# Edges of the second tile: from TensorE products to a ScalarE write into PSUM, with that tile's other sign made on GpSimd

## The chip, the cores and the metric

One core of a Trainium2 chip runs the whole kernel. The metric is the device time of one execution in microseconds (us), taken as the median of several runs of the same program.

## The reference

Two graph layers over one dense 4096 x 4096 edge matrix `adj` (about 0.4% of it non-zero), each added to its input and normalised over the features. The first layer is what the change touches: attention with H = 8 heads, where node i looks at node j with a score made of two node terms and an edge term.

```python
a_src = jnp.einsum('nhd,hd->nh', h, attn_src)
a_dst = jnp.einsum('nhd,hd->nh', h, attn_dst)
attn = a_src[:, None, :] + a_dst[None, :, :]
attn = attn + adj_matrix[:, :, None] * edge_W[:, 0] + edge_b
attn = jnp.where((adj_matrix > 0)[:, :, None], attn, -jnp.inf)
attn = jnp.where(attn >= 0, attn, ALPHA * attn)
attn = jax.nn.softmax(attn, axis=1)
h_out = jnp.einsum('ijh,jhd->ihd', attn, h).reshape(n, H * D)
```

A projection and a layer norm follow, and then a second, single-head edge softmax with its own weighted sum.

## The kernel before

The destination nodes are cut into 4 blocks of 1024 columns, the source nodes into 32 tiles of 128 rows. A tile of the transposed matrix is 128 x 1024 f32. Two tiles make a **pair**, q = 0 and q = 1, and there are 64 pairs. A pair has 16 **slots**, one for each head and tile, in the order (head 0, q 0), (head 0, q 1), (head 1, q 0) and so on. This is the main stage. A set-up comes before it; the projection and the second layer come behind it and are not touched.

One slot runs through four engines.

- TensorE keeps the score of the slot in PSUM. `z_ps[:, q]` is two banks wide. At a pair's first slot for each tile, `raw_edges` (L533) starts it with 4 times the edges: three bf16 parts of the f32 tile (`upper(adj_in)`, `upper(rest)`, `lower(rest)`), each times `id_4`, four times the identity, over two halves, so six products (L539). Then, for each head, `next_head` (L543, L546) adds the difference of the node rows to the next head in two products. `raw_edges` waits for the tile's parts (`parts_ready`), and its end (`adj_mm`) lets the tile's buffer be loaded again.
- VectorE turns the score into a logit with one instruction over 128 x 1024 (L1007): the larger of the score and a column, minus an entry of `vals`. `vals[:, r]` holds two versions of the tile, for the two signs of a head's edge weight: in the first half "no edge minus edge", in the second 5 times its absolute value. At the start of a pair VectorE also marks, for both tiles of the next pair, where there is no edge (`no_edges`, L902, twice).
- ScalarE takes the exponential (L721), and in slots 10 and 12 makes the second half of `vals` for the two tiles of the next pair (`both_signs`, L696). In the first pair of a block it also copies the sums of the block before out of PSUM, in slots 2 and 9 (`leave`, L715).
- TensorE multiplies the weights with the node features (`gather`, L560), some slots later.

GpSimd prepares the next pair (`prepare`, L456): for both tiles the first half of `vals` (L437), for both tiles the remainders `rest` (L442) and their lower parts (L444), and the features of this pair's two tiles (`hidden`, L449 and L451), which wait until TensorE has used those of the pair before. Once a block it also scales the sums of the block before (L475).

What orders the slots are counts. TensorE starts on slot s when the logits of slot s - 2 are done, as both use the same two banks. VectorE starts on slot s when its two products are done (`z_mm`), and in the first slot of each tile when `both_signs` is done (`abs_ready`, L1002). So at the change of pairs TensorE does two groups of six products, the first behind slot 14, the second behind slot 15 of the pair before.

SyncE loads `adj_in` tiles (L343), each behind `neg_ready` (the first half of `vals` is made) and `adj_mm`.

## Time and profile before

| | us |
|---|---|
| median of 3 runs | 1685.59 (1683.79 to 1685.6) |
| the profiled execution, its own time | 1682.4 |
| its span, first to last instruction | 1680.6 |
| VectorE busy | 1548.6 |
| ScalarE busy | 1490.8 |
| TensorE products busy | 1401.6 |
| GpSimd busy | 902.8 |

The main stage takes the time from about 29 us to 1371 us of the span. Busy times of neighbouring instructions on one engine overlap a little, so how long one instruction holds its engine is read from the distance of two starts and not from its length. In the rows below L is a line of the kernel, PE is TensorE, DVE is VectorE, ACT is ScalarE and POOL is GpSimd. An arrow ahead of an engine's name tells what ended the idle time of the instruction.

### The profile page before, as it was taken

The page shows a single profiled execution, that of the slowest core. Times are in us where ns is not written, and L with a number is a line of the kernel's source. Part 1 is how long each engine was busy: PE and PEld are TensorE (multiplying, and loading weights), DVE is VectorE, ACT ScalarE, POOL GpSimd, SP SyncE. Part 2 cuts the span into 40 slices and gives each one's busy share as a digit, 9 for nine tenths or more (in the row PEclk, how much of TensorE's full clock was granted, in tenths as well). Part 3 has the DMA queues.
Part 4 walks back from the last instruction along what each step waited for, and adds up shares of the span by engine and source line. Part 5 has one row for each costly group of instructions (what it writes and reads, how often), then busy time and mean ns, then how long its engine had stood idle before and what let it go on. Part 6 is the DMA issues. An engine that isn't in the chain of part 4 may idle for free.

```text
span 1680.6 us, 37744 instructions
## 1 busy us (share of the span) xinstructions
PE 1401.6 (83%) x13214; PEld 603.4 (36%) x13278; DVE 1548.6 (92%) x1568; ACT 1490.8 (89%) x1551; POOL 902.8 (54%) x667
## 2 busy tenths in 40 slices
PE   5888888888888888888888888888888884799997
PEld 2222222222222222222222222222222243799997
DVE  7899999999999999999999999999999988677865
ACT  4899999999999999999999999999999985678874
POOL 1666666666666667666666676666666733000000
PEclk8899999999999999999999999999999997899999
DMA  5111111111111211111112111111121101988774
GB/s 174 49 52 51 50 50 50 50 51 52 51 50 51 75 50 50 51 52 51 50 51 75 50 50 51 52 51 50 51 75 50 50 27 50 347 279 312 271 274 147
DMA packets 50528, 148.04 MB, mean 88 GB/s; under 512 B 6784, under 2 KB 15488, under 8 KB 50464
## 3 DMA queue, kind: packets, MB, share of 16 engines
q1 hardware_dynamic: 50464, 147.17, 26.7%
q8 instruction: 42, 0.69, 0.2%
q14 instruction: 22, 0.18, 0.0%
HBM read 144.13 MB, written 2.62 MB: 87 GB/s over the span
## 4 chain that ended last, share of the span: by engine, by line
DVE 37%; PE 36%; issue 24%; DVEq 2%; POOL 1%; DMA 1%; SPq 0%; ACT 0%; POOLq 0%
DVE big L1007 34%; PE ps L667 14%; PE ps L539 10%; PE ps L546 5%; PE ps L560 5%; DVEq L1005 2%; PE ps L612 1%; DMA rows_sb<-rows 1%; DVE fifth L1213 1%; POOL big L494 0%; DVE stat L1222 0%; DVEq L1007 0%; DVE y_sum L1203 0%; DVE big L1200 0%; DVE big L1195 0%
## 5 line engine op out<-in xcount | busy, mean ns | idle before, releaser
L1007 DVE SCALAR_TENSOR_TENSOR big<-ps,low_d,fifth 128x1024 f32<-128x1024 f32 x1024 | 1232.4, 1276 | 32.7 <-PE ps L546 32.2
L721 ACT ACTIVATE big<-big,w_exp 128x1024 f32<-128x1024 f32 x1024 | 1151.8, 1144 | 79.7 <-DVE big L1007 52.1
L560 PE MATMUL ps<-big,h_tile 128*32 128x256 f32 x8192 | 629.5, 391 | 3.6 <-POOL h_tile L451 3.6
L546 PE MATMUL ps<-q_rows,pick_sb 24*128 24x512 bf16 x2048 | 399.6, 387 | 164.5 <-DVE big L1007 159.5
L437 POOL TENSOR_TENSOR fifth<-fifth,adj_in 128x1024 f32<-128x1024 f32 x128 | 325.9, 2566 | 386.9 <-DVE fifth L902 351.7
L546 PEld LDWEIGHTS ps<-q_rows,pick_sb 24*128 24x128 bf16 x2048 | 96.2, 91 | 639.2 <-DVE big L1007 553.8
L560 PEld LDWEIGHTS ps<-big,h_tile 128*32 128x32 f32 x8192 | 175.6, 108 | 230.3 <-issue 190.0
L444 POOL TENSOR_TENSOR rest<-rest 128x1024 bf16<-128x1024 f32 x128 | 243.1, 1899 | 10.0
L442 POOL TENSOR_TENSOR rest<-adj_in 128x1024 f32<-128x1024 f32 x128 | 242.5, 1895 | 0.0
L667 PE MATMUL ps<-fifth,big 128*128 (+1 forms) x2048 | 230.5, 276 | 2.8 <-DVE big L1262 2.8
L667 PEld LDWEIGHTS ps<-fifth,big 128*128 128x128 f32 x2048 | 230.3, 193 | 2.9 <-DVE big L1262 2.9
L857 ACT ACTIVATE big<-agg,stat 128x1024 f32<-128x1024 f32 x128 | 154.3, 1237 | 52.6 <-PE ps L667 41.9
L1262 DVE SCALAR_TENSOR_TENSOR big<-agg,big 128x1024 f32<-128x1024 f32 x128 | 150.9, 1221 | 49.9 <-ACT big L857 49.8
L539 PE MATMUL ps<-rest,id 128*128 128x512 bf16 x512 | 137.1, 389 | 0.0
L696 ACT ACTIVATE fifth<-fifth 128x1024 f32<-128x1024 f32 x130 | 135.4, 1042 | 1.5 <-DVE fifth L944 1.5
L539 PE MATMUL ps<-adj_in,id 128*128 128x512 bf16 x192 | 64.9, 392 | 58.9 <-DVE big L1007 53.9
L449 POOL TENSOR_TENSOR h_tile<-hid,f_all 128x128 f32 (+1 forms) x128 | 51.7, 404 | 79.5 <-PE ps L560 79.5
L902 DVE TENSOR_SCALAR fifth<-adj_in 128x1024 f32<-128x1024 f32 x130 | 83.4, 682 | 6.0 <-DMA adj_in<-adjT 5.6
L539 PEld LDWEIGHTS ps<-rest,id 128*128 128x128 bf16 x512 | 49.2, 96 | 67.1 <-issue 1.1
L539 PEld LDWEIGHTS ps<-adj_in,id 128*128 128x128 bf16 x256 | 14.6, 97 | 76.9 <-issue 65.7
L612 PE MATMUL ps<-fuse_c,agg 128*128 128x256 f32 x128 | 32.1, 414 | 9.1 <-POOL agg L491 6.2
L494 POOL TENSOR_TENSOR big<-fifth,rows_sb 128x512 f32<-128x512 f32 x8 | 10.3, 1289 | 44.0 <-DVE fifth L1213 44.0
(136 smaller groups left out, 293.0 us busy)
## 6 DMA issues: line engine op xcount, KB each, us to landing
adj_in<-adjT SPq DMA_DIRECT2D x128, 512.0 KB, 4.0
agg<-adjT SPq DMA_DIRECT2D x128, 512.0 KB, 5.0
z_wide<-z_inv_rows SPq DMA_DIRECT2D x32, 128.0 KB, 4.7
big<-xT SPq DMA_DIRECT2D x4, 512.0 KB, 5.8
adj_in<-x SPq DMA_DIRECT2D x4, 512.0 KB, 4.2
out<-big SPq DMA_DIRECT2D x8, 256.0 KB, 5.9
big<-pick SPq DMA_DIRECT2D x1, 512.0 KB, 7.9
q_rows<-big SPq DMA_DIRECT2D x24, 16.0 KB
```

What stands on the lines that cost most here:

```text
L437: nc.gpsimd.tensor_tensor(vals[:, r, 0:IB], vals[:, r, IB:2 * IB], adj_in[:, r, :], ALU.subtract).then_inc(neg_ready, 1)
L442: nc.gpsimd.tensor_tensor(rest[:, q, :], adj_in[:, r, :], upper(adj_in[:, r, :]), ALU.subtract).then_inc(rest_ready, 1)
L444: nc.gpsimd.tensor_tensor(lower(rest[:, q, :]), rest[:, q, :], upper(rest[:, q, :]), ALU.subtract).then_inc(parts_ready, 1)
L539: last = nc.tensor.matmul(z_ps[:, q, b, :], id_4[:, :], part[:, b * HALF:(b + 1) * HALF], start=n == 0, stop=n == 2, skip_group_check=True)
L546: last = nc.tensor.matmul(z_ps[:, q, b, :], pick_sb[b * HP:b * HP + QT, h, :], q_rows[b * HP:b * HP + QT, ib * IB + b * HALF:ib * IB + (b ...
L560: last = nc.tensor.matmul(acc[c * HP:(c + 1) * HP, g, b, half * QUART:(half + 1) * QUART], h_tile[:, q, g * HG + c, :], weights[:, q, g * ...
L667: last = nc.tensor.matmul(sums1(s, t), e_all[:, q % ES, t * P:(t + 1) * P], fifth[:, bass.ds(jt * XW, F + 1)], start=start and t % 2 == 0, ...
L696: nc.scalar.activation(vals[:, r, IB:2 * IB], vals[:, r, 0:IB], ACT.Abs, scale=1.0 / ALPHA).then_inc(abs_ready, 1)
L721: nc.scalar.activation(weights[:, q, h, :], weights[:, q, h, :], ACT.Exp, scale=w_exp[:, h:h + 1]).then_inc(weight_ready, 1)
L857: nc.scalar.activation(e_all[:, q % ES, :], ring[:, q, :], ACT.Exp, scale=stat[:, 4, bass.ds(jt, 1)], bias=stat[:, 5, 0:1]).then_inc(e_raw, 1)
L1007: nc.vector.scalar_tensor_tensor(out=weights[:, q, h, :], in0=z_ps[:, q, :, :].rearrange("p b n -> p (b n)"), scalar=low_d[:, bass.ds((jt ...
L1262: nc.vector.scalar_tensor_tensor(out=e_all[:, q % ES, :], in0=ring[:, q, :], scalar=0.0, in1=e_all[:, q % ES, :], op0=ALU.not_equal, op1=A ...
```

## The change

For the tile q = 1 of each pair, ScalarE writes 4 times the edges into `z_ps[:, 1]` itself (`raw_b`), ahead of the exponential of the last slot of the pair before and behind the wait for that slot's logits. TensorE's `raw_edges` does q = 0 only, and waits at slot 1 for `raw_copied`. `rest` has one tile in place of two. ScalarE's `both_signs` does q = 0 only, after slot 11. The second half of `vals` of q = 1 is made by GpSimd in two steps, 5 times the tile (`fives`) and its sum with the mark of no edge. GpSimd's list has another order. VectorE waits at slot 1 for that sum (`signs_b_ready`), and in the set-up it makes the parts of one tile only.

```diff
@@ SyncE
-                    sp.wait_ge(adj_mm, kk * AHEAD + r + 1)
+                    sp.wait_ge((adj_mm, raw_copied)[r % 2], kk * AHEAD + r + 1)
@@ GpSimd
+            nc.gpsimd.memset(five_col[:, :], 1.0 / ALPHA).then_inc(zeroed, 1)
...
-            def adj_parts(k, r, q):
-                pool.wait_ge(adj_mm, AHEAD - 1 + k)
-                nc.gpsimd.tensor_tensor(rest[:, q, :], adj_in[:, r, :], upper(adj_in[:, r, :]), ALU.subtract).then_inc(rest_ready, 1)
-                pool.wait_ge(rest_ready, k + 1)
-                nc.gpsimd.tensor_tensor(lower(rest[:, q, :]), rest[:, q, :], upper(rest[:, q, :]), ALU.subtract).then_inc(parts_ready, 1)
...
             def prepare(kp, jj, r):
-                for q in range(2):
-                    no_edge_minus(kp * 2 + 2 + q, (r + 2 + q) % AHEAD)
-                adj_parts(kp * 2 + 2, (r + 2) % AHEAD, 0)
-                for q in range(2):
-                    hidden(kp * 2 + q, jj * 2 + q, q)
-                adj_parts(kp * 2 + 3, (r + 3) % AHEAD, 1)
+                nxt = (r + 2) % AHEAD
+                no_edge_minus(kp * 2 + 2, nxt)
+                pool.wait_ge(no_edge_ready, kp * 2 + 4)
+                pool.wait_ge(signs_b_ready, kp + 1)
+                nc.gpsimd.tensor_tensor(fives[:, :], adj_in[:, nxt + 1, :], five_col[:, 0:1].to_broadcast([P, IB]), ALU.mult).then_inc(fives_ready, 1)
+                no_edge_minus(kp * 2 + 3, nxt + 1)
+                hidden(kp * 2, jj * 2, 0)
+                pool.wait_ge(adj_mm, AHEAD + kp * 2 + 2)
+                nc.gpsimd.tensor_tensor(rest[:, :], adj_in[:, nxt, :], upper(adj_in[:, nxt, :]), ALU.subtract).then_inc(rest_ready, 1)
+                hidden(kp * 2 + 1, jj * 2 + 1, 1)
+                pool.wait_ge(rest_ready, kp + 2)
+                nc.gpsimd.tensor_tensor(lower(rest[:, :]), rest[:, :], upper(rest[:, :]), ALU.subtract).then_inc(parts_ready, 1)
+                pool.wait_ge(fives_ready, kp + 1)
+                nc.gpsimd.tensor_tensor(vals[:, nxt + 1, IB:2 * IB], vals[:, nxt + 1, IB:2 * IB], fives[:, :], ALU.add).then_inc(signs_b_ready, 1)
@@ TensorE, a pair's slot s
-                    if h == 0:
-                        raw_edges(kp, m, q, r + q)
+                    if s == 0:
+                        raw_edges(kp, m, r)
+                    if s == 1:
+                        pe.wait_ge(raw_copied, AHEAD + kp * 2 + 2)
                     next_head(ib, q, h)
@@ ScalarE
+            def raw_b(m, r):
+                act.wait_ge(adj_arrived[r], m * 16 + 16)
+                nc.scalar.activation(z_ps[:, 1, :, :].rearrange("p b n -> p (b n)"), adj_in[:, r, :], ACT.Identity, scale=4.0).then_inc(raw_copied, 2)
...
                     act.wait_ge(score_ready, SC0 + kp * SLOTS + s + 1)
+                    if s == SLOTS - 1 and not last:
+                        raw_b(m + (r + 2) // AHEAD, (r + 3) % AHEAD)
                     nc.scalar.activation(weights[:, q, h, :], weights[:, q, h, :], ACT.Exp, scale=w_exp[:, h:h + 1]).then_inc(weight_ready, 1)
...
-                    if s in (10, 12):
-                        q = (s - 10) // 2
-                        both_signs(kp * 2 + 2 + q, (r + 2 + q) % AHEAD)
+                    if s == 11:
+                        both_signs(kp * 2 + 2, (r + 2) % AHEAD)
@@ VectorE
-            nc.vector.tensor_tensor(rest[:, 1, :], adj_in[:, 1, :], upper(adj_in[:, 1, :]), ALU.subtract).then_inc(rest_ready, 1)
             first_minus(1)
-            first_parts(1)
...
-                    if h == 0:
-                        dve.wait_ge(abs_ready, k + 1)
+                    if first and h == 0:
+                        dve.wait_ge(abs_ready, q + 1)
+                    elif s == 0:
+                        dve.wait_ge(abs_ready, kp + 2)
+                    elif s == 1:
+                        dve.wait_ge(signs_b_ready, kp + 1)
```

ScalarE's loops are also unrolled by two pairs, so that the last pair can leave out the write for a pair that does not exist.

## Rows read from the trace of the kernel before

**Rows 1.** The page: busy time by engine, the chain by line, the costliest group.
```profile
PE 1401.6 (83%) x13214; PEld 603.4 (36%) x13278; DVE 1548.6 (92%) x1568; ACT 1490.8 (89%) x1551; POOL 902.8 (54%) x667
DVE big L1007 34%; PE ps L667 14%; PE ps L539 10%; PE ps L546 5%; PE ps L560 5%; DVEq L1005 2%; PE ps L612 1%; DMA rows_sb<-rows 1%; DVE fifth L1213 1%; POOL big L494 0%; DVE stat L1222 0%; DVEq L1007 0%; DVE y_sum L1203 0%; DVE big L1200 0%; DVE big L1195 0%
L1007 DVE SCALAR_TENSOR_TENSOR big<-ps,low_d,fifth 128x1024 f32<-128x1024 f32 x1024 | 1232.4, 1276 | 32.7 <-PE ps L546 32.2
```

**Rows 2.** The waits: who waited for whom, us in total, times, longest.
```profile
DVE big L1007 <- PE ps L546: 32.2, 65, 3.6
```

**Rows 3.** Timeline of VectorE around one change of pairs: start, length, instructions.
```profile
465.80 8.43 DVE L1007 SCALAR_TENSOR_TENSOR big<-ps,low_d,fifth 128x1024 f32<-128x1024 f32 x7
474.14 1.28 DVE L902 TENSOR_SCALAR fifth<-adj_in 128x1024 f32<-128x1024 f32 x2
475.34 1.28 DVE L1007 SCALAR_TENSOR_TENSOR big<-ps,low_d,fifth 128x1024 f32<-128x1024 f32 x1
...
477.06 16.78 DVE L1007 SCALAR_TENSOR_TENSOR big<-ps,low_d,fifth 128x1024 f32<-128x1024 f32 x14 [0.44 <-PE ps L546]
```

**Rows 4.** Timeline of TensorE around the same change of pairs.
```profile
473.40 0.39 PE L539 MATMUL ps<-adj_in,id 128*128 128x512 bf16 x1 [0.86 <-DVE big L1007]
...
474.63 0.39 PE L546 MATMUL ps<-q_rows,pick_sb 24*128 24x512 bf16 x2
...
476.41 0.39 PE L546 MATMUL ps<-q_rows,pick_sb 24*128 24x512 bf16 x2
...
478.40 0.39 PE L546 MATMUL ps<-q_rows,pick_sb 24*128 24x512 bf16 x2 [0.15 <-DVE big L1007]
```

**Rows 5.** Timeline of ScalarE ahead of and over the same change of pairs.
```profile
469.35 1.04 ACT L696 ACTIVATE fifth<-fifth 128x1024 f32<-128x1024 f32 x1
470.30 2.17 ACT L721 ACTIVATE big<-big,w_exp 128x1024 f32<-128x1024 f32 x2
472.38 1.04 ACT L696 ACTIVATE fifth<-fifth 128x1024 f32<-128x1024 f32 x1
473.33 4.48 ACT L721 ACTIVATE big<-big,w_exp 128x1024 f32<-128x1024 f32 x4
```

**Rows 6.** Groups by line and form: busy us, mean ns of one, idle before.
```profile
L696 ACT ACTIVATE fifth<-fifth 128x1024 f32<-128x1024 f32 x130 | 135.4, 1042 | 1.5 <-DVE fifth L944 1.5
L857 ACT ACTIVATE big<-agg,stat 128x1024 f32<-128x1024 f32 x128 | 154.3, 1237 | 52.6 <-PE ps L667 41.9 <-DVE stat L1255 10.6
L715 ACT COPY agg<-ps 128x512 f32 x12 | 6.3, 577 | 0.0
L475 POOL TENSOR_TENSOR agg<-agg,z_wide 128x1024 f32 x6 | 14.2, 2381 | 0.0
L949 DVE TENSOR_TENSOR rest<-rest 128x1024 bf16<-128x1024 f32 x2 | 2.7, 1357 | 0.0
```

**Rows 7.** Timeline of GpSimd over the pair that begins there.
```profile
474.90 2.77 POOL L437 TENSOR_TENSOR fifth<-fifth,adj_in 128x1024 f32<-128x1024 f32 x1 [5.72 <-DVE fifth L902]
...
477.62 2.38 POOL L437 TENSOR_TENSOR fifth<-fifth,adj_in 128x1024 f32<-128x1024 f32 x1
...
485.63 0.40 POOL L449 TENSOR_TENSOR h_tile<-hid,f_all 128x128 f32 x1 [1.30 <-PE ps L560]
...
486.12 1.89 POOL L442 TENSOR_TENSOR rest<-adj_in 128x1024 f32<-128x1024 f32 x1
488.10 1.90 POOL L444 TENSOR_TENSOR rest<-rest 128x1024 bf16<-128x1024 f32 x1
```

**Rows 8.** Windows: length, busy us (count) by engine, granted clock, DMA.
```profile
380.00:1370.00 990.00, 828.27 (x8126) 247.82 (x8174) 970.20 (x860) 941.01 (x868) 659.48 (x482) 1.00 0.18 54
46.00:50.00 4.00, 3.92 (x28) 0.84 (x28) 1.88 (x2) 0.83 (x1) 3.92 (x4) 0.50 0.00 0
```

**Rows 9.** Timeline of VectorE in the first pair, first and last of six waits.
```profile
47.85 1.28 DVE L1007 SCALAR_TENSOR_TENSOR big<-ps,low_d,fifth 128x1024 f32<-128x1024 f32 x1 [3.63 <-PE ps L546]
...
56.71 1.28 DVE L1007 SCALAR_TENSOR_TENSOR big<-ps,low_d,fifth 128x1024 f32<-128x1024 f32 x1 [0.53 <-PE ps L546]
```

More of the change, by code:

```diff
@@ L122, in gnn_kernel @@
         id_4 = sb("id_4", [P, P], BF16)
-        rest = sb("rest", [P, 2, IB])
+        rest = sb("rest", [P, IB])
+        fives = sb("fives", [P, IB])
         pick_sb = sb("pick_sb", [QB, H, P], BF16)
@@ L208, in gnn_kernel @@
         parts_ready = sem("parts_ready")
+        raw_copied = sem("raw_copied")
+        fives_ready = sem("fives_ready")
+        signs_b_ready = sem("signs_b_ready")
         id_ready = sem("id_ready")
@@ L391, in _ @@
                 sp.wait_ge(neg_ready, STEPS + r + 1)
-                sp.wait_ge(adj_mm, STEPS + r + 1)
+                sp.wait_ge((adj_mm, raw_copied)[r % 2], STEPS + r + 1)
                 sp.dma_start(adj_in[:, r, :].rearrange("p (t f) -> p t f", f=F), x[r * IB:(r + 1) * IB, :].rearrange("(t p) f -> p t f", p=P)).then_inc(adj_arrived[r], 16)
@@ L527, in largest_d, with raw_edges @@
             def largest_d():
-                pe.wait_ge(zeroed, 5)
+                pe.wait_ge(zeroed, 6)
                 pe.wait_ge(d_diag_ready, 1)
                 nc.tensor.matmul(ps[:, 0, 0:H], ones[:, :], top_diag[:, :], start=True, stop=True).then_inc(d_top_mm, 1)
-            def raw_edges(kp, m, q, r):
+            def raw_edges(kp, m, r):
                 pe.wait_ge(adj_arrived[r], m * 16 + 16)
-                pe.wait_ge(parts_ready, kp * 2 + q + 1)
-                for n, part in enumerate((upper(adj_in[:, r, :]), upper(rest[:, q, :]), lower(rest[:, q, :]))):
+                pe.wait_ge(parts_ready, kp + 1)
+                for n, part in enumerate((upper(adj_in[:, r, :]), upper(rest[:, :]), lower(rest[:, :]))):
                     for b in range(NH):
-                        last = nc.tensor.matmul(z_ps[:, q, b, :], id_4[:, :], part[:, b * HALF:(b + 1) * HALF], start=n == 0, stop=n == 2,
+                        last = nc.tensor.matmul(z_ps[:, 0, b, :], id_4[:, :], part[:, b * HALF:(b + 1) * HALF], start=n == 0, stop=n == 2,
                                                 skip_group_check=True)
-                last.then_inc(adj_mm, 1)
+                last.then_inc(adj_mm, 2)
             def next_head(ib, q, h):
@@ L707, in _ @@
                     nc.scalar.copy(pick_sb[:, :, :], pick_in[0:QB]).then_inc(id_ready, 1)
-            for r in range(2):
-                both_signs(r, r)
+            both_signs(0, 0)
+            raw_b(0, 1)
+            both_signs(1, 1)
             def leave(ib, g):
@@ L715, in leave, with pair @@
                     nc.scalar.copy(agg[:, g, bass.ds(ib * IB + b * HALF, HALF)], acc[:, g, b, :]).then_inc(agg_ready[g], 1)
-            def pair(ib, kp, r, previous=False, first=False):
+            def pair(ib, kp, m, r, previous=False, first=False, last=False):
                 for s in range(SLOTS):
@@ L728, in pair, with two_pairs @@
                         leave(ib - 1, 1)
-                    if s in (10, 12):
-                        q = (s - 10) // 2
-                        both_signs(kp * 2 + 2 + q, (r + 2 + q) % AHEAD)
-            def block_weights(ib, previous):
-                kp = ib * PAIRS
-                pair(ib, kp, 0, previous, not previous)
-                pair(ib, kp + 1, 2)
-                with act.Fori(1, PAIRS // 2) as jj:
-                    pair(ib, kp + jj * 2, 0)
-                    pair(ib, kp + jj * 2 + 1, 2)
-            block_weights(0, False)
-            with act.Fori(1, NB) as ib:
-                block_weights(ib, True)
+                    if s == 11:
+                        both_signs(kp * 2 + 2, (r + 2) % AHEAD)
+            def two_pairs(ib, jj, previous=False, first=False, last=False):
+                kp, m = ib * PAIRS + jj * 2, ib * (PAIRS // 2) + jj
+                pair(ib, kp, m, 0, previous, first)
+                pair(ib, kp + 1, m, 2, last=last)
+            two_pairs(0, 0, first=True)
+            with act.Fori(1, PAIRS // 2) as jj:
+                two_pairs(0, jj)
+            with act.Fori(1, NB - 1) as ib:
+                two_pairs(ib, 0, previous=True)
+                with act.Fori(1, PAIRS // 2) as jj:
+                    two_pairs(ib, jj)
+            two_pairs(NB - 1, 0, previous=True)
+            with act.Fori(1, PAIRS // 2 - 1) as jj:
+                two_pairs(NB - 1, jj)
+            two_pairs(NB - 1, PAIRS // 2 - 1, last=True)
             leave(NB - 1, 0)
@@ L930, in _ @@
             no_edges(0, 0)
-            nc.vector.tensor_tensor(rest[:, 0, :], adj_in[:, 0, :], upper(adj_in[:, 0, :]), ALU.subtract).then_inc(rest_ready, 1)
+            nc.vector.tensor_tensor(rest[:, :], adj_in[:, 0, :], upper(adj_in[:, 0, :]), ALU.subtract).then_inc(rest_ready, 1)
             dve.wait_ge(q_summed, QC)
@@ L1032, in _ @@
                     two_pairs(ib, jj)
-            dve.wait_ge(abs_ready, STEPS + 2)
-            dve.wait_ge(parts_ready, STEPS + 2)
+            dve.wait_ge(abs_ready, STEPS // 2 + 2)
+            dve.wait_ge(signs_b_ready, STEPS // 2 + 1)
             def check(n, z, tmp):
```

19 lines of the change are left out of this document (11 added, 8 removed).

## The prediction

> **What bounds the kernel now.** I read the page first. VectorE is busy for 92% of the span, and in the chain its logits (L1007) hold 34%, but TensorE's six-product groups (L539) hold 10%, although TensorE is less busy than VectorE or ScalarE [rows 1]. A chain that leaves the busiest engine for a less busy one says that the busiest engine waits there at regular places. The waits say how much: VectorE waited for `next_head` 65 times, 32.2 us in all [rows 2]. Six of these waits lie in the first pair, where TensorE still has half its clock (3.63 us the first, 0.53 us the last, about 6.1 us together) [rows 9, 8]. The other 26.1 us are 59 waits of 0.44 us, about one to a pair. The timelines say where: in slot 1.
>
> Times at that change of pairs: the last logits of the old pair end at 465.80 + 8.43 = 474.23; call this moment T. VectorE marks two tiles and starts slot 0 at T + 1.11. Its next 14 slots start (16.78 - 1.28) / 13 = 1.19 us apart, so slot 1 could start at T + 2.30. It starts at 477.06, T + 2.83, and the row names `next_head` [rows 3]. TensorE explains it: the products of slot 0 start at 474.63 and those of slot 1 at 476.41; the 1.78 us between them are the second group of six products behind the products of slot 0 [rows 4]. So VectorE loses 0.53 us here: 0.44 us idle, and 0.08 us by which neighbouring instructions otherwise overlap (1.276 long, 1.19 apart). Elsewhere in a pair it runs without gaps.
>
> **The change part by part.**
>
> TensorE loses one group of six products in each pair. With that alone the slot-1 products could run directly behind those of slot 0. VectorE would gain 0.53 us a pair, as far as nothing else is late in slot 1.
>
> What takes its place is the ScalarE write. Its time of start comes from ScalarE's backlog. Today `both_signs` holds ScalarE for 0.95 us (469.35 to 470.30) and an exponential for 1.04 us (two from 470.30 to 472.38) [rows 5]. Slots come 1.19 us apart, so one `both_signs` makes the next exponential 0.95 + 1.04 - 1.19 = 0.80 us late (plus 0.04 us that it needs in any case), and each slot after it gives 0.15 us back. Today, with two of them, the exponential of slot 15 starts as the third of the group at 473.33, at 475.41, T + 1.18. With one, after slot 11, exponentials 12, 13 and 14 start 0.84, 0.69 and 0.54 us late, and the write, first in slot 15, starts at T + 0.39.
>
> The write's length: no row shows ScalarE writing 128 x 1024 into PSUM. The nearest is L696, the same size and engine, constant scale, SBUF to SBUF: 1.04 us. The upper bound is L857 with a scale and a bias from memory, 1.24 us; below, a copy of half the size out of PSUM takes 0.58 us, which leaves no room much under 0.9 us for the whole [rows 6]. I take 1.04: the write ends at T + 1.43. TensorE starts 0.06 us after what it waited for (478.40 against the end of slot 1's logits at 477.06 + 1.28), and VectorE starts 0.65 us after the start of the two products (476.41 to 477.06) [rows 3, 4]. So slot 1 can start at T + 1.43 + 0.71 = T + 2.14; VectorE itself is there at T + 2.30. The wait is gone with 0.16 us to spare. At 0.9 us it is gone too; at 1.24 us slot 1 is ready at T + 2.34, and 0.04 us a pair stay.
>
> The exponential of slot 15 then starts behind the write, at about T + 1.34, and that of slot 0 is needed only at T + 1.11 + 1.28 = T + 2.39, so ScalarE is level again. It does 16 exponentials, one `both_signs` and one write, 16 x 1.04 + 2 x 0.95 = 18.5 us, in a pair of 15 x 1.19 + 2.39 = 20.3 us. The cover is there, but it is a cover: in three pairs `leave` comes in slot 9, two copies of 0.58 us [rows 6], and makes the write some 0.6 us later. There slot 1 keeps about today's wait.
>
> GpSimd loses two instructions of the second tile's parts (1.9 us each) and gains `fives` and the sum. Bounds for these: 1.89 us (L442, a narrow second operand) [rows 7] and 2.38 us (L475, two f32 tiles) [rows 6]; I take 2.38. From its start at T + 0.67: 2.77, 2.38, 2.38 [rows 7], first `hidden` 0.5 (485.63 to 486.12), `rest` 2.0 (486.12 to 488.10); the second `hidden` waits for TensorE as today, until 485.63, T + 11.4, or half a microsecond sooner; then 0.5, 2.0 and 2.4 [rows 7]. It ends near T + 16. VectorE needs the sum in slot 1 of the next pair, at T + 22.6. Cost nothing, with over 6 us in hand. TensorE needs the first tile's parts at about T + 19.5 and has them by T + 14.
>
> Here a rule weighs against the change. The row: the first L437 takes 2.77 us and the second 2.38 [rows 7]; the first starts while VectorE's second `no_edges` runs. The Trainium skill, SBUF — State Buffer, section Who interferes with whom, says: a copying or scaling instruction of VectorE in a two-port mode and a GpSimd instruction lock each other out, and whoever comes first goes on to its end. The row agrees: GpSimd came second and is 0.39 us longer.
>
> What this case shows of it is a delay of GpSimd, not of VectorE. The list ends 4 us ahead of the next `no_edges` (T + 20.2), except where the two L475 of a block (2 x 2.38 us) are appended, three times; there they may touch, under 1 us in all. If the list came late in every pair, that is rival E.
>
> VectorE itself: the same instructions and the same count of waits. In the set-up it loses two instructions, about 1.36 us each at most (L949) [rows 6]; I count nothing for them, as TensorE's first products are late there for other reasons, and up to 2.5 us if they were on the path. The first pair gains otherwise: the features that TensorE waits for there come behind two L437, `fives` and no longer two parts, so 2 x 1.9 - 2.38 = 1.4 us earlier, and slot 1 comes earlier too. I take 2 us, between 0 and 4. SyncE's queue: the second tile of a pair is free for loading earlier than today (the write ends before `adj_mm` did), and what it waits for otherwise, L437, comes 2.4 us later in a list that has a whole pair of lead. Nothing.
>
> Sum: 60 pairs x (0.44 + 0.08) = 31 us, plus 2 in the first pair: 33 us. **What is late next** is VectorE itself; but in slot 0 TensorE's products (474.63) allow a start at 475.28, and VectorE starts at 475.34 [rows 3, 4]: 0.06 us in hand, so no further gain could be had there.
>
> The profiled execution took 1682.4 us, 1.8 us more than its span, and 1649.4 after the change by this sum. The median of the runs lies 3.2 us above it, so I forecast 1652.6 us.
>
> **The rivals.**
>
> A, the write is late, but not too late. Each 0.1 us beyond the 0.16 us in hand costs 6 us. With 1.24 us of length and 0.1 us more backlog, slot 1 keeps 0.14 us: 1661; with 0.3 us kept, 1671. For it: the margin is small beside a sum of 2.14 us. Against: each of its steps but the length comes from a row of the very place.
>
> B, no change: the gap is filled by another wait in slot 0 or 1, as the 0.06 us in hand at slot 0 are little. For it to eat 0.5 us a pair, products that this change leaves alone would have to come 0.5 us later. 1680 to 1690.
>
> C, slower, since the wait for ScalarE takes the place of the one removed. It decides at a write that ends at T + 2.12 (today's T + 2.83 less 0.71), a length of 1.73 us; at 2.0 us each pair loses 0.27 us, 17 us in all: 1703. No ScalarE row of this size is over 1.24 us, and Exp and Abs follow each other today without a gap [rows 5].
>
> D, slower, by TensorE's clock. It is granted in full (1.00, 2.4 GHz) through the main stage with products busy 828 of 990 us, and half (0.50, 1.2 GHz) at 46 to 50 us, where they were busy 3.92 of 4 us [rows 8]. The second group goes, some 1.4 us of 17.4 us busy in a pair, which leaves 79%. At half the clock a pair would take about 1.6 times its 20.3 us, 12 us more; in one pair of twenty that is 36 us, and 1689. TensorE: Matmul & The Clock Gate in the Trainium skill, section Part 1: The HAM clock gate, lets the clock fall after idleness, which speaks for D. The row speaks against it: a stage with idle time at each slot was granted the full clock throughout.
>
> E, slower, by GpSimd's port: the list ends later than T + 20.2, 4 us beyond the sum above, and an instruction of 2.38 us stands ahead of `no_edges`; in each pair that is up to 152 us, 1800. For it: the two new instructions are not in the trace. Against: both bounds are, and to be 4 us late both would have to take twice the upper one.
>
> **How the numbers follow.** Forecast 0.78, A 0.12, B 0.04, C, D and E 0.02 each. Within 0.2% (3.4 us) a measurement of this kernel cannot tell a change from none. Faster: forecast and A, 0.90. Same: B, 0.04. Slower: C, D and E, 0.06. The range: all favourable ends (4 us in the first pair, 0.05 us of slot 0 in every other pair, runs like the profiled one) give 1646; at the other end half of A, 1668.
>
> **What would show it.** The row of L1007 shows idle time for `next_head` near 5 us in place of 32; slot 1 starts 1.19 us after slot 0; pairs take 20.3 us in place of 20.8. The write takes 1.0 to 1.1 us and starts 0.4 us after slot 15's logits; GpSimd's sum ends 4 us ahead of the next `no_edges`; the granted clock stays 1.00. I would be wrong if TensorE's slot-1 products show ScalarE as their releaser and VectorE a wait behind them, if L902 grows, or if the clock falls.

## The result, and the profile after

The kernel after takes 1675.96 us, median of its runs (1668.49 to 1685.29 us), against 1684.55 us before on the same chips: a ratio of 0.9947 (95% interval 0.9929 to 0.9965). That is a gain of 8.6 us where 33 us were forecast. A run more than 1.5% above the fastest of its kernel is left out of the ratios; here it is one of 19, at 1702.64 us. The profiled execution took 1670.07 us, 1.8 us more than its span.

The page of the kernel after, lines that answer to [rows 1], with the granted clock by slices of the span and the groups of the new instructions:

```profile
PE 1363.4 (82%) x12894; PEld 575.2 (34%) x12894; DVE 1544.2 (93%) x1566; ACT 1497.3 (90%) x1551; POOL 927.5 (56%) x668
...
PEclk8899999889999997999999979999999797899999
...
DVE big L1034 33%; PE ps L678 14%; PE ps L569 6%; PE ps L555 4%; ACT big L741 3%; DVEq L1032 2%; ACT ps L712 1%; DVE fifth L927 1%; PE ps L623 1%; DVE fifth L1240 1%; DVEq L1034 0%; SPq L326 0%; PE ps L519 0%; PE ps L548 0%; POOL big L503 0%
L1034 DVE SCALAR_TENSOR_TENSOR big<-ps,low_d,fifth 128x1024 f32<-128x1024 f32 x1024 | 1231.0, 1275 | 23.8 <-PE ps L555 23.6
...
L471 POOL TENSOR_TENSOR fifth<-fifth,fives 128x1024 f32<-128x1024 f32 x64 | 152.3, 2380 | 0.0
...
L462 POOL TENSOR_TENSOR fives<-adj_in,five_col 128x1024 f32<-128x1024 f32 x64 | 121.1, 1892 | 0.0
...
L712 ACT ACTIVATE ps<-adj_in 128x1024 f32<-128x1024 f32 x64 | 64.4, 1007 | 6.1 <-DVE big L1034 6.1
```

The logits are L1034 now, `next_head` L555, the products of the edges L548, the ScalarE write L712. The six-product groups were 10% of the chain and are gone from its head (L548, 0%). But VectorE still waits 23.6 us for `next_head`, where about 5 were expected (4.2 us of it in the first pair, 15.0 in the four stretches of half clock shown below), and the clock line, nine tenths and more of full speed over most of the span, has dips to 7 and 8 in the middle.

VectorE's timeline around an ordinary change of pairs of the kernel after (columns as in [rows 3]):

```profile
365.72 1.28 DVE L927 TENSOR_SCALAR fifth<-adj_in 128x1024 f32<-128x1024 f32 x2
366.92 19.15 DVE L1034 SCALAR_TENSOR_TENSOR big<-ps,low_d,fifth 128x1024 f32<-128x1024 f32 x16
```

The sixteen slots of a pair now run in one stretch, (19.15 - 1.28) / 15 = 1.19 us apart, slot 1 among them. The 0.44 us of [rows 3] are gone; most pairs take 20.28 us, where 20.8 was the usual length before.

ScalarE and TensorE around another change of pairs, T = 319.65 us:

```profile
315.97 1.04 ACT L707 ACTIVATE fifth<-fifth 128x1024 f32<-128x1024 f32 x1
316.92 3.21 ACT L741 ACTIVATE big<-big,w_exp 128x1024 f32<-128x1024 f32 x3
320.04 1.01 ACT L712 ACTIVATE ps<-adj_in 128x1024 f32<-128x1024 f32 x1
```

```profile
318.51 0.62 PE L548 MATMUL ps<-adj_in,id 128*128 128x512 bf16 x2 [0.55 <-DVE big L1034]
318.98 1.06 PE L548 MATMUL ps<-rest,id 128*128 128x512 bf16 x4
319.97 0.39 PE L555 MATMUL ps<-q_rows,pick_sb 24*128 24x512 bf16 x2
321.19 0.39 PE L555 MATMUL ps<-q_rows,pick_sb 24*128 24x512 bf16 x2 [0.83 <-ACT ps L712]
321.51 0.64 PE L569 MATMUL ps<-big,h_tile 128*32 128x256 f32 x8
322.10 0.39 PE L555 MATMUL ps<-q_rows,pick_sb 24*128 24x512 bf16 x2
322.42 0.64 PE L569 MATMUL ps<-big,h_tile 128*32 128x256 f32 x8
323.29 0.49 PE L555 MATMUL ps<-q_rows,pick_sb 24*128 24x512 bf16 x2 [0.23 <-DVE big L1034]
323.71 1.08 PE L569 MATMUL ps<-big,h_tile 128*32 128x256 f32 x8
```

The write starts at T + 0.39 and takes 1.01 us, and the products of slot 1 follow at 321.19, early enough for VectorE. Between the products of slot 0 and of slot 1 TensorE now stands for 0.83 us (at most changes 0.55 to 0.67); before, it ran the second group there, without a gap from 474.63 to the products of slot 1 at 476.41 [rows 4]. And at 323.3, T + 3.8, its rows change: the eight products of a gather take 1.08 us in place of 0.64. The clock has fallen.

Windows of the kernel after (columns as in [rows 8]):

```profile
70.00:323.00 253.00, 204.09 (x2072) 59.13 (x2068) 253.00 (x226) 247.23 (x226) 172.56 (x122) 1.00 0.15 52
323.50:343.90 20.40, 20.40 (x138) 4.46 (x136) 16.15 (x13) 16.23 (x15) 10.83 (x9) 0.50 0.06 20
344.00:634.00 290.00, 232.76 (x2354) 67.29 (x2352) 289.33 (x259) 281.89 (x260) 199.29 (x142) 1.00 0.18 57
634.10:654.50 20.40, 20.40 (x138) 4.49 (x138) 16.37 (x13) 16.12 (x15) 15.63 (x11) 0.50 0.05 20
```

Over the main stage the clock is 1.00 (2.4 GHz), as before, but for four stretches of 20.5 us at 0.50 (1.2 GHz), which begin at 323.5, 634.1, 965.2 and 1296.3 us, each at T + 3.7 to T + 3.9 of a change of pairs. In such a stretch VectorE waits in most slots:

```profile
333.25 1.28 DVE L1034 SCALAR_TENSOR_TENSOR big<-ps,low_d,fifth 128x1024 f32<-128x1024 f32 x1 [0.27 <-PE ps L555]
334.80 1.28 DVE L1034 SCALAR_TENSOR_TENSOR big<-ps,low_d,fifth 128x1024 f32<-128x1024 f32 x1 [0.27 <-PE ps L555]
```

A slot takes 1.55 us there in place of 1.19, and the pair 25.88 us in place of 20.28. So the profiled execution holds 4 x 5.6 = 22.4 us of half clock, and without them it would be 1670.07 - 22.4 = 1647.7 us; the forecast for it was 1649.4. The runs differ by how often the clock falls: one fall is 10.2 us of lost clock in 1668, 0.006 of the mean, and the compared runs go from 1668.49 us at a mean clock of 0.959 to 1685.29 us at 0.938. The median stands 28 us above the 1647.7, five falls. The run of 1702.64 us had a mean clock of 0.919; by its time and by its clock alike that is an estimated ten falls.

### The profile page after: what moved, and what is told of

Same layout as the page of the kernel before. It is cut to its first block, busy times and chain, and to the rows that moved or that the text cites. A ratio compares the mean times of both kernels' runs of the same rounds, so it can differ in the third digit from the quotient of the medians.

```text
span 1668.3 us, 37133 instructions
## 1 busy us (share of the span) xinstructions
PE 1363.4 (82%) x12894; PEld 575.2 (34%) x12894; DVE 1544.2 (93%) x1566; ACT 1497.3 (90%) x1551; POOL 927.5 (56%) x668
## 4 chain that ended last, share of the span: by engine, by line
DVE 37%; issue 28%; PE 25%; ACT 5%; DVEq 3%; SPq 1%; POOL 1%; DMA 0%; ACTq 0%; POOLq 0%
DVE big L1034 33%; PE ps L678 14%; PE ps L569 6%; PE ps L555 4%; ACT big L741 3%; DVEq L1032 2%; ACT ps L712 1%; DVE fifth L927 1%; PE ps L623 1%; DVE fifth L1240 1%; DVEq L1034 0%; SPq L326 0%; PE ps L519 0%; PE ps L548 0%; POOL big L503 0%
## 5 line engine op out<-in xcount | busy, mean ns | idle before, releaser
L1034 DVE SCALAR_TENSOR_TENSOR big<-ps,low_d,fifth 128x1024 f32<-128x1024 f32 x1024 | 1231.0, 1275 | 23.8 <-PE ps L555 23.6
L569 PE MATMUL ps<-big,h_tile 128*32 128x256 f32 x8192 | 654.2, 405 | 1.6 <-POOL h_tile L451 1.6
L555 PE MATMUL ps<-q_rows,pick_sb 24*128 24x512 bf16 x2048 | 410.8, 398 | 209.4 <-DVE big L1034 161.3
L555 PEld LDWEIGHTS ps<-q_rows,pick_sb 24*128 24x128 bf16 x2048 | 97.0, 91 | 694.2 <-DVE big L1034 572.5
L471 POOL TENSOR_TENSOR fifth<-fifth,fives 128x1024 f32<-128x1024 f32 x64 | 152.3, 2380 | 0.0
L469 POOL TENSOR_TENSOR rest<-rest 128x1024 bf16<-128x1024 f32 x64 | 121.5, 1899 | 0.0
L462 POOL TENSOR_TENSOR fives<-adj_in,five_col 128x1024 f32<-128x1024 f32 x64 | 121.1, 1892 | 0.0
L466 POOL TENSOR_TENSOR rest<-adj_in 128x1024 f32<-128x1024 f32 x64 | 121.1, 1892 | 0.0
L548 PE MATMUL ps<-adj_in,id 128*128 128x512 bf16 x128 | 40.0, 393 | 42.2 <-DVE big L1034 37.2
L712 ACT ACTIVATE ps<-adj_in 128x1024 f32<-128x1024 f32 x64 | 64.4, 1007 | 6.1 <-DVE big L1034 6.1
L707 ACT ACTIVATE fifth<-fifth 128x1024 f32<-128x1024 f32 x66 | 68.8, 1042 | 0.3 <-DVE fifth L969 0.3
L548 PE MATMUL ps<-rest,id 128*128 128x512 bf16 x256 | 69.0, 391 | 0.0
```

The costliest lines, as they stand in the source:

```text
L462: nc.gpsimd.tensor_tensor(fives[:, :], adj_in[:, nxt + 1, :], five_col[:, 0:1].to_broadcast([P, IB]), ALU.mult).then_inc(fives_ready, 1)
L466: nc.gpsimd.tensor_tensor(rest[:, :], adj_in[:, nxt, :], upper(adj_in[:, nxt, :]), ALU.subtract).then_inc(rest_ready, 1)
L469: nc.gpsimd.tensor_tensor(lower(rest[:, :]), rest[:, :], upper(rest[:, :]), ALU.subtract).then_inc(parts_ready, 1)
L471: nc.gpsimd.tensor_tensor(vals[:, nxt + 1, IB:2 * IB], vals[:, nxt + 1, IB:2 * IB], fives[:, :], ALU.add).then_inc(signs_b_ready, 1)
L555: last = nc.tensor.matmul(z_ps[:, q, b, :], pick_sb[b * HP:b * HP + QT, h, :], q_rows[b * HP:b * HP + QT, ib * IB + b * HALF:ib * IB + (b ...
L569: last = nc.tensor.matmul(acc[c * HP:(c + 1) * HP, g, b, half * QUART:(half + 1) * QUART], h_tile[:, q, g * HG + c, :], weights[:, q, g * ...
```

## The experiments

The question is why the clock falls, and why only behind some changes of pairs. The first theory, G in the expectations, was that TensorE's idle time around the change of pairs does it. Its rivals were T (the theory, not the moment T of a change of pairs), that TensorE has fewer products in all, and W, that the write of ScalarE into PSUM has to do with it. Later runs weigh G2 (a fall follows a stretch that lacks about a slot's worth of products, wherever in the pair it lies), P (the falls in the first pairs of a block have another cause), B (the fall comes with an event in the 14th pair of a block) and R (the length of a pair decides which changes are followed by a fall).

**spread.** The kernel after with the gathers of slots 1 to 8 one slot earlier, so that slot 0 has products too, and one gather each of slots 13 and 14 one slot later:

```diff
-LATE = {s: (s - 1,) for s in range(1, 9)}
-EARLY = {9: (0,), 10: (1,), 11: (2,), 12: (3,), 13: (4, 5), 14: (6, 7)}
+LATE = {s: (s,) for s in range(8)}
+EARLY = {9: (0,), 10: (1,), 11: (2,), 12: (3,), 13: (4,), 14: (5, 6), 15: (7,)}
...
```

> The changed kernel with the same products in another order: each group-1 gather one slot earlier (the first now in slot 0, behind that slot's two products), and one group-0 gather moved from slot 14 to slot 15. Theory G (the clock falls because TensorE stands idle around the change of pairs, ahead of and behind the one group of six products that is left): the granted clock stays 1.00 from 70 us to the end of the main stage, no pair over 21 us, profile 1668 - 22 = 1646 us, runs within 3 us of each other. Theory T (it falls because there are fewer products in all) and theory W (it falls because ScalarE writes into PSUM): four falls or more of some 5.6 us each, 1668 to 1685 us.

It took 1806.4 us, a ratio of 1.0722 (1.0707 to 1.0737). The main stage, and TensorE in the middle of a pair:

```profile
70.00:1490.00 1420.00, 1242.01 (x10282) 315.93 (x10340) 1291.82 (x1124) 1254.17 (x1135) 882.61 (x627) 0.80 0.15 49
```

```profile
497.46 0.39 PE L555 MATMUL ps<-q_rows,pick_sb 24*128 24x512 bf16 x2 [0.23 <-DVE big L1034]
498.65 0.39 PE L555 MATMUL ps<-q_rows,pick_sb 24*128 24x512 bf16 x2 [0.80 <-DVE big L1034]
498.97 0.64 PE L569 MATMUL ps<-big,h_tile 128*32 128x256 f32 x8
499.84 0.60 PE L555 MATMUL ps<-q_rows,pick_sb 24*128 24x512 bf16 x2 [0.23 <-DVE big L1034]
```

The expectation by G, no falls, missed. There is none left at a change of pairs, but nearly every pair now has one at T + 11.7 to T + 14.5, 63 in all. The edit had only moved the hole: slot 8 has no gather any more, TensorE stands 0.80 us behind its two products, and a slot later it runs at half clock. The change of pairs is nothing special then: falls come in the middle of a pair too, behind a hole of about the same size. Here the slots ahead of it have 0.23 us of idle time each; at the change of pairs of the kernel after, the slots ahead of slot 15 follow each other without a gap.

**zero_gap** and **zero_else.** The kernel after with three products by a weight of zero added to a sum in PSUM, which they leave as it is; in zero_gap in slot 0, where the second group stood, in zero_else in slots 3, 5 and 7. The first pair of each block has none.

```diff
...
+            def zero_products(n):
+                for b in range(n):
+                    nc.tensor.matmul(acc[:, 0, b % NH, :], id_0[0:QB, :], pick_sb[:, 0:4, :].rearrange("p h n -> p (h n)"), start=False, stop=True, skip_group_check=True)
...
+                    if s in {0: 3} and not start:
+                        zero_products({0: 3}[s])
```

> The changed kernel with three products by zero weights more in slot 0 of each pair but the first of a block, added to the sums, which they leave as they are: they stand behind slot 0's two products, where TensorE waits 0.83 us for ScalarE. G: no fall in the main stage, 1646 to 1648 us. T: no fall either, if three products are enough (half of the group that went). W: four falls or more, 1668 to 1685 us.

> The same three products by zero weights in each pair, but one each in slots 3, 5 and 7, into idle pieces of 0.23 us, with the idle stretch of slot 0 as it was. G: the clock falls as in the changed kernel, four or more times, 1668 to 1685 us. T: no fall, 1646 to 1648 us, the same as with the three products in slot 0.

zero_gap took 1652.2 us (1649.12 to 1660.25), a ratio of 0.9817 (0.9791 to 0.9843); zero_else 1688 to 1696 us, 1.0039 (1.0015 to 1.0064), and in a fourth run, not in the ratio, 1718.68. Both are some us above what G expected of them. Their main stages, zero_gap first:

```profile
70.00:1340.00 1270.00, 1049.88 (x10459) 307.29 (x10517) 1266.11 (x1126) 1238.10 (x1135) 884.72 (x627) 0.99 0.16 54
```

```profile
70.00:1380.00 1310.00, 1107.38 (x10485) 317.87 (x10545) 1273.93 (x1127) 1242.08 (x1135) 888.63 (x630) 0.95 0.16 53
```

The same number of products, 36 to 44 us apart. In zero_gap one fall is left, at 1015 us, 3.9 us into a first pair of a block, which has no zero products. In zero_else there are seven in the main stage, all at T + 3.7 to T + 4.4. T falls: it is not how many products there are but where. This is how the gap looks when it is filled (TensorE, zero_gap, the same place as above):

```profile
320.05 0.39 PE L557 MATMUL ps<-q_rows,pick_sb 24*128 24x512 bf16 x2
320.37 0.82 PE L580 MATMUL ps<-pick_sb,id 56*128 56x512 bf16 x3
321.26 0.39 PE L557 MATMUL ps<-q_rows,pick_sb 24*128 24x512 bf16 x2
```

The products end as the write does, so they cost VectorE nothing.

**pe_only.** The kernel before with TensorE's second group left out and nothing in its place, so that the second tile's edges are missing from its logits.

```diff
...
-                    if h == 0:
+                    if s == 0:
                         raw_edges(kp, m, q, r + q)
...
+                    if s == 1:
+                        pe.wait_ge(parts_ready, kp * 2 + 2)
```

> The kernel before with the second group of six products left out and nothing in its place (the second tile's edges are missing from its scores; ScalarE and GpSimd do what they did before). G: pairs take 20.3 us as in the changed kernel, and the clock falls too, at least four times, as the idle stretch behind slot 0's products is there without any write: 1668 to 1690 us. W: no fall, 1648 to 1652 us. If pairs stayed at 20.8 us, the wait in slot 1 had another cause than the six products.

It took 1822 to 1840 us, a ratio of 1.0868 (1.0823 to 1.0913), far over the 1668 to 1690 that G expected. The pairs without a fall take 20.28 us, as after the change. But the clock falls behind most changes of pairs, at T + 3.4 to T + 5.3. That is read from the profiled execution, which at 1870.86 us was the longest and is not in the ratio: it has 46 falls and 0.72 over the main stage. The other three have a mean clock of 0.78 to 0.80 over the whole span, where the kernel before has 0.98. TensorE ahead of one of the falls:

```profile
752.47 0.39 PE L539 MATMUL ps<-adj_in,id 128*128 128x512 bf16 x1 [0.78 <-DVE big L1011]
...
754.70 0.64 PE L562 MATMUL ps<-big,h_tile 128*32 128x256 f32 x8 [0.40 <-ACT big L725]
755.82 0.39 PE L546 MATMUL ps<-q_rows,pick_sb 24*128 24x512 bf16 x2 [0.48 <-DVE big L1011]
...
757.46 1.08 PE L562 MATMUL ps<-big,h_tile 128*32 128x256 f32 x8
```

There is no ScalarE write here, so W falls: to take the products away is enough. Why there are so many more falls than in the kernel after was not tried.

**group_back** is the other half: the kernel after with TensorE's second group back and no ScalarE write, while GpSimd's and ScalarE's new order stay. The second tile takes the first tile's remainders, so its small parts are not its own.

```diff
...
-                    if s == 0:
-                        raw_edges(kp, m, r)
-                    if s == 1:
-                        pe.wait_ge(raw_copied, AHEAD + kp * 2 + 2)
+                    if h == 0:
+                        raw_edges(kp, m, q, r + q)
...
-                    if s == SLOTS - 1 and not last:
-                        raw_b(m + (r + 2) // AHEAD, (r + 3) % AHEAD)
...
```

> The changed kernel without ScalarE's write: TensorE does both groups of six products again (the second group takes the first tile's remainders, so the second tile's small parts are wrong), GpSimd's new list and ScalarE's single making of signs stay. G2: pairs of about 20.8 us as before the change, clock 1.00, 1680 to 1686 us: the moves to GpSimd and out of ScalarE are worth nothing by themselves and cost nothing. Rival: if GpSimd's list or VectorE's new wait held something, pairs over 20.9 us and more than 1688 us.

1680.29 us (1677.92 to 1683.05), a ratio of 0.9976 (0.9966 to 0.9986). Its main stage, and its wait for `next_head`:

```profile
70.00:1367.00 1297.00, 1087.04 (x10664) 325.14 (x10722) 1271.75 (x1127) 1181.73 (x1074) 886.06 (x628) 1.00 0.17 53
```

```profile
DVE big L1022 <- PE ps L554: 29.2, 66, 1.7
```

With the group, the clock stays at 1.00 and the wait is there again (29.2 us, against 32.2 in [rows 2]). What GpSimd and ScalarE do in another order costs nothing and is worth some 4 us. The rest of the change is one exchange: 0.53 us a pair won, the clock lost at times.

**zero_all.** zero_gap with the zero products also in the first pair of a block.

```diff
-                    if s in {0: 3} and not start:
+                    if s in {0: 3} and (previous or not start):
-                        zero_products({0: 3}[s])
+                        zero_products({0: 3}[s], 1 if start else 0)
```

> The three products by zero weights in slot 0 of every pair but the very first, so also in the first pair of a block, where the run before this had none and showed its one fall. Theory G2 (the clock falls behind a stretch in which TensorE misses one slot's worth of products, wherever in the pair that stretch lies): no fall from 70 us to the end of the main stage, 1645 to 1648 us, pairs of 20.28 us throughout. Rival P (the fall in the first pair of a block has another cause): one to four falls, 1650 to 1668 us.

1659.85 us (1658.9 to 1660.82), 0.9857 (0.9839 to 0.9874): 7.6 us more than zero_gap, where G2 had forecast 1645 to 1648. The first pairs of the blocks have no fall there, which speaks against P. One fall stays in the main stage, at 709.9 us, in the second pair of a block, where `leave` makes the write late:

```profile
706.97 0.82 PE L580 MATMUL ps<-pick_sb,id 56*128 56x512 bf16 x3
708.52 0.39 PE L557 MATMUL ps<-q_rows,pick_sb 24*128 24x512 bf16 x2 [0.73 <-ACT ps L721]
...
709.73 0.93 PE L571 MATMUL ps<-big,h_tile 128*32 128x256 f32 x8
```

Behind the filled stretch the wait for the write leaves 0.73 us again, and the clock falls 1.4 us after TensorE goes on. That speaks for the hole, and against B, as it is not the 14th pair. But the second pairs of the other two blocks have the same 0.73 us and no fall. The rest of the difference lies behind the main stage, in code that the edit doesn't touch: one place of the second layer, where TensorE's outer loop begins again, is 5.3 us longer.

**fill128.** zero_all with products of 128 rows in place of 56, and five of them in the second pair of a block:

```diff
-                    nc.tensor.matmul(acc[:, g, b % NH, :], id_0[0:QB, :], pick_sb[:, 0:4, :].rearrange("p h n -> p (h n)"), start=False, stop=True, skip_group_check=True)
+                    nc.tensor.matmul(acc[:, g, b % NH, :], id_0[:, :], upper(hid[:, 0:HALF]), start=False, stop=True, skip_group_check=True)
...
-                        zero_products({0: 3}[s], 1 if start else 0)
+                        zero_products(5 if second else 3, 1 if start else 0)
```

> The changed kernel with three products by zero weights over all 128 rows (56 rows before) in slot 0 of each pair, and five in the second pair of a block, where ScalarE's write is half a microsecond later and the last run had its one fall. G2: no fall between 70 us and the end of the main stage in the profile, pairs of 20.28 us, 1644 to 1648 us, runs within 4 us. Rival P (falls in the first pairs of a block have another cause): one to three falls, 1650 to 1665 us.

1655.38 us (1653.06 to 1658.12), 0.9827 (0.9814 to 0.984). Its main stage:

```profile
70.00:1336.00 1266.00, 1063.49 (x10542) 308.17 (x10540) 1264.73 (x1125) 1236.76 (x1134) 885.46 (x627) 1.00 0.16 55
```

No fall is left, and the main stage ends at 1336.96 us: 32.8 us before the end that it has in the kernel before (1369.77), and 21.9 us before the one after the change (1358.82). The forecast sum was 33. The whole time missed G2's 1644 to 1648 us, since what follows the main stage takes 319.3 us, against 309.4 after the change, at the same place as in zero_all and ahead of the second layer's first exponential. Why was not tried. By the whole time, fill128 is not told apart from zero_gap, and both beat the two kernels of this case.

**spread_fill** and **split** ask whether a hole in the middle of a pair is like one at its change. spread_fill is spread with two zero products of 56 rows in slot 8 (not in the first pair of a block). split is the kernel after with the gathers of one group cut into sixteen halves over slots 0 to 8, where slots 2 and 6 have one half and the others two (the lines of `gather` that halve a product are not shown):

```diff
+                    if s in {8: 2} and not start:
+                        zero_products({8: 2}[s], 0)
```

```diff
-LATE = {s: (s - 1,) for s in range(1, 9)}
+LATE = {0: (0, 1), 1: (2, 3), 2: (4,), 3: (5, 6), 4: (7, 8), 5: (9, 10), 6: (11,), 7: (12, 13), 8: (14, 15)}
```

> The order of the first experiment, which left slot 8 without a gather and had a fall in each pair from there, with two products by zero weights in slot 8 of each pair but the first of a block (as long as the missing gather). G2: the falls in the middle of the pairs are gone, at most one for each of the three first pairs of a block that have no filling, 1646 to 1665 us in place of 1806. Rival (the new order itself lowers the clock): falls in most pairs as before, 1780 to 1810 us.

> The changed kernel without any product that does nothing: the group-1 gathers are cut into 16 halves of 128 columns and spread over slots 0 to 8 instead of 8 whole ones over slots 1 to 8, two in slot 0, and one in each of slots 2 and 6. G2: slot 0's idle stretch is filled with work, and what is missing is cut into two pieces of half a gather in the middle of the pair; no falls or a few, 1644 to 1660 us, if the halves take no more than 0.3 us each. Rival (the middle of a pair bears no missing work at all, as in the first experiment): falls in most pairs, over 1750 us.

spread_fill took 1717.79 us, 1.0205 (1.0173 to 1.0237), split 1732.75 us, 1.0285 (1.0261 to 1.0308). Main stages, spread_fill first:

```profile
70.00:1403.00 1333.00, 1146.51 (x10394) 306.32 (x10452) 1275.23 (x1124) 1244.29 (x1134) 881.00 (x626) 0.91 0.15 52
```

```profile
70.00:1432.00 1362.00, 1169.40 (x14316) 426.15 (x14308) 1281.38 (x1125) 1246.04 (x1135) 884.46 (x627) 0.87 0.16 51
```

Both missed what G2 expected of them (1646 to 1665 and 1644 to 1660 us). Two products in the hole of slot 8 bring its falls from 63 to 28, but don't end them. Three of the 28 lie in the first pairs of the blocks, which have no filling; the other 25 lie in pairs whose hole is filled, as here (TensorE of spread_fill, ahead of the fall at 623.5 us):

```profile
622.12 0.39 PE L557 MATMUL ps<-q_rows,pick_sb 24*128 24x512 bf16 x2 [0.27 <-DVE big L1043]
```

TensorE stands for 0.27 us there, where it stands for 0.23 us in the slots beside it, so standing still is not all that counts. The two zero products of 56 rows take 0.60 us in place of a gather of 0.64 us over 128 rows; whether these products are too little or the new order itself does the rest was not told apart. split has 25 falls, at T + 5.2, T + 8.8 to T + 9.0 and T + 11.7, and none at a change of pairs, though no slot lacks more than half a gather and TensorE stands for no longer than 0.45 us at a time in the 4 us ahead of any of them. So falls also come in the middle of a pair, against an event of the change of pairs, and less than the slot's worth of G2 can be enough. Neither run says how much filling is.

**long** and **long_back** ask why only some changes are followed by a fall. Each `no_edges` of VectorE is cut into four instructions, which makes a pair 0.4 us longer; long is the kernel after with it, long_back is group_back with it.

```diff
-                nc.vector.tensor_scalar(vals[:, r, IB:2 * IB], adj_in[:, r, :], 0.0, NO_EDGE, ALU.is_le, ALU.mult).then_inc(no_edge_ready, 1)
+                for b in range(4):
+                    c = slice(b * IB // 4, (b + 1) * IB // 4)
+                    last = nc.vector.tensor_scalar(vals[:, r, IB:2 * IB][:, c], adj_in[:, r, c], 0.0, NO_EDGE, ALU.is_le, ALU.mult)
+                last.then_inc(no_edge_ready, 1)
```

> The changed kernel with each mark of no edge on VectorE cut into four instructions, which makes a pair about 0.4 us longer and touches nothing on TensorE. Theory B (the clock falls once a block through something that the block does in its 14th pair): four falls again, in the same pairs, 1668 + 64 x 0.4 = 1694 us. Theory R (each change of pairs can bring a fall, and which ones do depends on how the pair's length meets a rhythm of the clock's own): falls in other pairs and another number of them, anything from none (1672 us) to one in most pairs (1850 us).

> The longer pairs of the run before (each mark of no edge in four instructions), with TensorE's second group in place of ScalarE's write. If the length of a pair alone brings the falls: half of the pairs again, over 1800 us. G2: the length only picks among changes of pairs that have the idle stretch; with the second group in place none falls, and as these marks stand where VectorE waits for TensorE anyway, 1680 to 1700 us.

long took 1836.78 us, 1.091 (1.0837 to 1.0982), long_back 1694.66 us, 1.0066 (1.005 to 1.0081). Main stages, long first:

```profile
70.00:1519.00 1449.00, 1240.40 (x10306) 320.21 (x10360) 1330.74 (x1498) 1250.49 (x1135) 898.30 (x628) 0.79 0.14 48
```

```profile
70.00:1388.00 1318.00, 1123.96 (x10732) 327.69 (x10730) 1305.23 (x1499) 1183.30 (x1074) 897.83 (x628) 0.98 0.17 52
```

0.4 us in a pair of 20.3 turn four falls into 32, at T + 3.5 to T + 4.6, and 1676 us into 1837. It is not the marks as such: with the group there, three falls remain, each in the pair in which VectorE inverts a block's sums and TensorE stands 2.2 us behind it, as here (TensorE of long_back):

```profile
541.15 0.39 PE L554 MATMUL ps<-q_rows,pick_sb 24*128 24x512 bf16 x2 [2.20 <-DVE big L1025]
...
543.54 0.60 PE L554 MATMUL ps<-q_rows,pick_sb 24*128 24x512 bf16 x2
```

G2 had expected no fall there, but each stands behind a hole, and longer than the others. B falls by the number of falls. R is not shown alone: the longer marks also let TensorE stand longer behind slot 1. In long the idle time ahead of the products of slot 2 is 0.64 us, where the kernel after had none or little:

```profile
529.16 0.39 PE L555 MATMUL ps<-q_rows,pick_sb 24*128 24x512 bf16 x2 [0.64 <-DVE big L1037]
```

This row is from a change that no fall follows. The change before it, at 500.2 us, has the same 0.64 us (at 503.10), and a fall.

## Why the prediction was right or wrong

**The wait and the pair: right.** Slot 1 starts 1.19 us after slot 0, and the pair takes the 20.3 us of the forecast. In three pairs, the second of a block, `leave` makes the write late and slot 1 starts 1.70 us after slot 0, as the prediction had it. Rival B falls.

**The write: right.** It starts at T + 0.39, to the hundredth as worked out from ScalarE's backlog, and takes 1.01 us, where 1.04 was taken and 0.9 to 1.24 allowed. A and C, which both lived on this length, fall.

**GpSimd: right, and dear on one term.** In most pairs the list ends at T + 15.5 (T + 16 was worked out). `fives` takes 1.89 us, the lower of its two bounds, where the upper was taken; the sum takes its upper, 2.38. The end of GpSimd's list in the pair that ends at T = 319.65, and the start of the next (the view of [rows 7]):

```profile
312.53 2.38 POOL L471 TENSOR_TENSOR fifth<-fifth,fives 128x1024 f32<-128x1024 f32 x1
320.33 2.77 POOL L444 TENSOR_TENSOR fifth<-fifth,adj_in 128x1024 f32<-128x1024 f32 x1 [5.42 <-DVE fifth L927]
```

5.4 us lie between them, so E falls. The first instruction of the list is still 0.4 us longer than the second (2.77 against 2.37), as in [rows 7], and costs nothing.

**The first pair: right.** Its own gain, less a start that lies 0.6 us later, is 2.0 us, the 2 that were taken.

**The sum: right for the work, in fill128.** With the clock held, the main stage is 32.8 us shorter, against 33.

**The clock: wrong, and this step decides.** The prediction wrote of rival D: "The row speaks against it: a stage with idle time at each slot was granted the full clock throughout", and it weighed the removed products by what they leave of a pair, "which leaves 79%". It gave D 0.02, and its forecast held that "the granted clock stays 1.00", which put the loss of clock at nothing. The row was read for the wrong thing. It shows that the idle times of the kernel before do no harm, but not that others would not: the stretch of [rows 4] was the one in which the removed group kept TensorE at work from slot 0 to slot 1. A mean over the pair can't show what goes there: the kernel after is granted 1.00 from 70 to 323 us with products busy 204 of 253 us (81%), and then falls with nothing else changed; zero_gap and zero_else have the same products and one fall against seven. The time for which TensorE stands between slot 0 and slot 1 (0.55 to 0.83 us) could be had from the prediction's own figures: slot 0's products end 0.8 us after T [rows 4], and the write that those of slot 1 wait for was to end at T + 1.43, so some 0.7 us.

D's price was off as well. It took a slow pair at 12 us, by doubling all busy time of TensorE. The rows show that the products of a slot take 0.91 us at full clock (one gather and one `next_head`, from 321.51 to 322.42) and 1.55 us at half (from one waiting slot of VectorE to the next, 333.25 to 334.80), 1.7 times and not twice. Since a slot takes VectorE 1.19 us anyway, 0.36 us a slot is lost, and the pair loses 5.6 us. With D's three slow pairs at that price it would have been 17 us; in the compared runs it was four to seven, 22 to 39 us. So the result is the forecast's mechanism with D's laid over it: 1647.7 us and about five times 5.6 us in the median run.

The Trainium skill, TensorE: Matmul & The Clock Gate, section Part 1: The HAM clock gate, takes half speed as what is granted unless activity holds the full one. The runs agree, at both ends: without the group 0.72 over the main stage of pe_only's profiled execution, with the hole filled 1.00 over fill128's.

**Left open.** What picks the changes of pairs: four in the kernel after, 32 in long, 46 in pe_only. Within the kernel after it is not the length of the hole. TensorE ahead of the products of slot 1 at three changes, the first without a fall, the second with the fall at 965.2 us, the third again without one:

```profile
922.27 0.39 PE L555 MATMUL ps<-q_rows,pick_sb 24*128 24x512 bf16 x2 [0.67 <-ACT ps L712]
...
962.85 0.39 PE L555 MATMUL ps<-q_rows,pick_sb 24*128 24x512 bf16 x2 [0.67 <-ACT ps L712]
...
719.27 0.39 PE L555 MATMUL ps<-q_rows,pick_sb 24*128 24x512 bf16 x2 [1.48 <-ACT ps L712]
```

The first two have the same idle times in front of slot 0 as well (0.62 us). The third is the second pair of a block, where `leave` makes the write late; the holes of 1.48 us in these three pairs are the longest of the main stage behind the first pair, and no fall follows any of them. So at the change of pairs the hole is what makes a fall possible, as zero_gap against zero_else shows, and something else picks when it comes. That long has more falls fits R, but long doesn't tell whether the length of the pair or the longer idle time does it. Nor was it told apart whether 56 rows or 128, three products or five, are what fills a hole, or why the part behind the main stage is longer in zero_all and fill128.

## What to carry to other kernels

Products that are taken from TensorE can have a second work, to keep its clock: look at the stretch where they stood, row by row, at how long the engine stands there without them and at what still runs there, and not at its busy share. Such rows tell that the clock may fall, and not in which iterations. Give a loss of clock a price from rows at half clock, and lay it over the forecast as a number of falls. If the changed kernel's granted clock dips, a few products by zero in the hole can cost less than the fall: three of them, in time that TensorE waited anyway, brought this kernel from 1676 to 1652 us.

## What was not expected of the hardware

That a kernel with one hole a pair keeps its clock in sixty pairs and loses it in four, 310.6, 331.1 and 331.1 us apart, and that 0.4 us more in a pair make it 32. A fall was long each time: 20.5 us in the kernel after, a whole pair, for 0.67 to 0.83 us of standing still, while three holes of 1.48 us had none. ScalarE writes 128 x 1024 into PSUM in 1.01 us, a little faster than it writes the same size into SBUF with another function (L707, 1.04 us as in [rows 5]). And GpSimd takes 1.89 us for a product whose second operand is one column spread over the row, 2.38 us for a sum of two f32 tiles.
